# A fused block on eight cores: weight slots, quantization layout and engine duties rearranged

## The diff under test

The gate and up weights and the down weights get slots of their own: seven of 512 KB (three powers an item become two) and six of 256 KB. Columns are permuted so that one partition belongs to one quantization group for all four column blocks; so zeros and scales are held once, (128 x 512) each, not four times, and all loads of the quantized weight come in one piece after the other weights. All low parts and the scaling of q are VectorE's; GpSimd keeps the powers of -1/2 and of e and the addition of the bias. A chunk has 125 features, not 128. Chunk 0 is computed with tokens on the partitions, term by term as its pieces come, and is transposed afterwards. In the other steps the low part of the weights is used last. Down products come in groups of two chunks. The warming products have 512 columns.

```diff
-RAW_SLOTS = 4
+FFN = 1248
+FFN_CHUNKS = -(-FFN // P)
+FFN_ROWS = -(-FFN // FFN_CHUNKS)
+GU_RAW_SLOTS = 7
+THIRD_RAW_SLOTS = 6
 GU_SLOTS = 3
-DOWN_SLOTS = 5
+DOWN_SLOTS = 4
 H_SLOTS = 3
 GU_BANKS = 4
-DOWN_LAG = 2
 BRANCH_STEP = 2
-EARLY_ITEMS = 2
-WARM_PRODUCTS = 46
...
-        raw = sb("raw", [P, RAW_SLOTS, PER_ITEM * H], F32)
+        gu_raw = sb("gu_raw", [P, GU_RAW_SLOTS, RAW_W], F32)
+        third_raw = sb("third_raw", [P, THIRD_RAW_SLOTS, H], F32)
...
-        q_zero = sb("q_zero", [P, K, H], F32)
-        q_scale = sb("q_scale", [P, K, H], F32)
+        q_zero = sb("q_zero", [P, H], F32)
+        q_scale = sb("q_scale", [P, H], F32)
...
+        DOWN_AT = {}
+        for f in range(LAST_CHUNK):
+            DOWN_AT.setdefault(step_of(f | 1) + 2 if f | 1 < LAST_CHUNK else STEPS, []).append(f)
...
+            def load_gu(i):
+                slot = i % GU_RAW_SLOTS
+                if i >= GU_RAW_SLOTS:
+                    if i == GU_RAW_SLOTS:
                         sp.wait_ge(first_gu_lo, 2)
                     else:
-                        sp.wait_ge(gu_lo, min(before, STEPS - 1))
-                sp.dma_start(raw[:, slot, :], weights[i, :, :]).then_inc(raw_loaded[slot], 16)
-            def load_q(k):
-                per = P // QGROUP
-                sp.dma_start(q_val[:, k, :].bitcast(I32), q_w[k * P:(k + 1) * P, :]).then_inc(q_loaded[k], 16)
+                        sp.wait_ge(gu_lo, gu_lo_count(i - GU_RAW_SLOTS))
+                    if i - GU_RAW_SLOTS == BRANCH_STEP:
+                        sp.wait_ge(point_copied, 1)
+                        sp.wait_ge(minus_disc_ready, 1)
+                if i == BRANCH_STEP:
+                    sp.dma_start(gu_raw[:, slot, :], branch[:, :]).then_inc(gu_loaded[slot], 16)
+                else:
+                    sp.dma_start(gu_raw[:, slot, 0:GUW], pairs[i - 2 - (i > BRANCH_STEP), :, :]) \
+                        .then_inc(gu_loaded[slot], 16)
+            def load_third(i):
+                slot = i % THIRD_RAW_SLOTS
+                if i >= THIRD_RAW_SLOTS:
+                    sp.wait_ge(third_lo, i - THIRD_RAW_SLOTS + 1)
+                sp.dma_start(third_raw[:, slot, :], thirds[i, :, :]).then_inc(third_loaded[slot], 16)
+            def load_q():
+                sp.dma_start(q_val[:, :, :].rearrange("p k n -> p (k n)").bitcast(I32), q_w[:, :]) \
+                    .then_inc(q_loaded, 16)
                 for dst, src in ((q_zero, q_zeros), (q_scale, q_scales)):
-                    sp.dma_start(dst[:, k, :], src[k * per:(k + 1) * per, :].unsqueeze(1)
-                                 .to_broadcast([per, QGROUP, H])).then_inc(q_loaded[k], 16)
+                    groups = src.shape[0]
+                    sp.dma_start(dst[:, :], src.unsqueeze(1).to_broadcast([groups, P // groups, H])) \
+                        .then_inc(q_loaded, 16)
             for i in range(TILES):
                 sp.dma_start(X[:, i, :], x[i * P:(i + 1) * P, :]).then_inc(x_loaded[i], 16)
-            sp.dma_start(raw[:, 0, 0:H], weights[0, :, 0:H]).then_inc(first_gu_loaded, 16)
-            sp.dma_start(raw[:, 0, H:GUW], weights[0, :, H:GUW]).then_inc(raw_loaded[0], 16)
-            for i in range(1, EARLY_ITEMS):
-                sp.dma_start(raw[:, i, 0:GUW], weights[i, :, 0:GUW]).then_inc(raw_loaded[i], 16)
-            for i in range(EARLY_ITEMS):
-                sp.dma_start(raw[:, i, GUW:], weights[i, :, GUW:]).then_inc(early_third_loaded[i], 16)
-            for i in range(EARLY_ITEMS, ITEMS):
-                load_item(i)
-                if i == EARLY_ITEMS:
-                    sp.dma_start(lp[:, :], local_point.unsqueeze(1)).then_inc(point_loaded, 16)
-                    sp.dma_start(disc[:, :], discount.unsqueeze(0).to_broadcast([P, POWERS - 1])) \
-                        .then_inc(discount_loaded, 16)
-                if Q_STEP <= i < Q_STEP + K:
-                    load_q(i - Q_STEP)
-                if i == ITEMS - 1:
-                    sp.dma_start(bias_sb[:, :], bias.unsqueeze(0).to_broadcast([P, H])) \
-                        .then_inc(bias_loaded, 16)
+            for i in range(2):
+                sp.dma_start(gu_raw[:, i, 0:H], first[2 * i, :, :]).then_inc(half_loaded[i], 16)
+                sp.dma_start(gu_raw[:, i, H:GUW], first[2 * i + 1, :, :]).then_inc(gu_loaded[i], 16)
+            for i in range(2, PAIRS):
+                load_gu(i)
+                if 0 <= i - 2 < STEPS:
+                    load_third(i - 2)
+            load_q()
+            sp.dma_start(bias_sb[:, :], bias.unsqueeze(0).to_broadcast([P, H])).then_inc(bias_loaded, 16)
...
-            def split_h(f):
-                pool.wait_ge(h_hi, f + 1)
-                pool.tensor_tensor(hT[:, f % H_SLOTS, 1, :], h[:, f % 2, :],
-                                   hT[:, f % H_SLOTS, 0, :].bitcast(F32), ALU.subtract).then_inc(h_lo, 1)
-            def scale_q(k):
-                pool.wait_ge(q_sub, k + 1)
-                pool.tensor_tensor(q_val[:, k, :], q_val[:, k, :], q_scale[:, k, :], ALU.mult) \
-                    .then_inc(q_mul, 1)
             for i in range(TILES):
                 inv_std(i)
-            for half in range(2):
-                pool.wait_ge(gu_hi, half + 1)
-                cols = slice(half * H, (half + 1) * H)
-                pool.tensor_tensor(gu_w[:, 0, 1, cols], raw[:, 0, cols], gu_w[:, 0, 0, cols].bitcast(F32),
-                                   ALU.subtract).then_inc(first_gu_lo, 1)
-            pool.wait_ge(discount_loaded, 16)
-            pool.tensor_scalar(minus_disc[:, :], disc[:, :], -1.0, None, ALU.mult).then_inc(minus_disc_ready, 1)
+            pool.wait_ge(gu_loaded[BRANCH_STEP], 16)
+            pool.tensor_copy(lp[:, :], gu_raw[:, BRANCH_STEP, POINT:DISCOUNT]).then_inc(point_copied, 1)
+            pool.tensor_scalar(minus_disc[:, :], gu_raw[:, BRANCH_STEP, DISCOUNT:RAW_W], -1.0, None, ALU.mult) \
+                .then_inc(minus_disc_ready, 1)
             pool.wait_ge(minus_disc_ready, 1)
             pool.tensor_tensor(coef[:, :], e_base[:, :], minus_disc[:, :], ALU.pow).then_inc(coef_ready, 1)
-            for s in range(1, STEPS + 1):
-                if chunk_of(s - 1) is not None:
-                    split_h(chunk_of(s - 1))
-                if Q_STEP + 1 <= s < Q_STEP + 1 + K:
-                    scale_q(s - Q_STEP - 1)
...
+            def half_term(s, half, part, xT, first, last):
+                rows = rows_of(s)
+                for k in range(K):
+                    col = half * H + k * P
+                    mm = pe.matmul(gu_bank[s % GU_BANKS][0:rows, half * T:(half + 1) * T],
+                                   gu_w[:, s % GU_SLOTS, part, col:col + rows], xT[:, k, :],
+                                   start=(first and k == 0), stop=(last and k == K - 1))
+                return mm
...
+            def first_term(i, ks, part, xT, first=False, last=False):
+                for k in ks:
+                    mm = pe.matmul(first_bank[i][:, 0:2 * P], xT[:, k, token_tile(i)],
+                                   gu_w[:, 0, part, 2 * k * P:2 * (k + 1) * P],
+                                   start=(first and k == ks[0]), stop=(last and k == ks[-1]))
+                return mm
+            def first_gate_up():
+                near, far = range(K // 2), range(K // 2, K)
+                pe.wait_ge(xT_hi_ready[0][0], 1)
+                pe.wait_ge(gu_hi, 1)
+                first_term(0, near, 0, xT_hi, first=True)
+                pe.wait_ge(xT_lo_ready[0], 1)
+                first_term(0, near, 0, xT_lo)
+                pe.wait_ge(first_gu_lo, 1)
+                first_term(0, near, 1, xT_hi)
+                pe.wait_ge(xT_hi_ready[0][2], 1)
+                first_term(1, near, 0, xT_hi, first=True)
+                first_term(1, near, 1, xT_hi)
+                pe.wait_ge(xT_hi_ready[0][1], 1)
+                pe.wait_ge(gu_hi, 2)
+                first_term(0, far, 0, xT_hi)
+                first_term(1, far, 0, xT_hi)
+                pe.wait_ge(xT_lo_ready[0], 3)
+                first_term(0, far, 0, xT_lo)
+                first_term(1, near, 0, xT_lo)
+                pe.wait_ge(first_gu_lo, 2)
+                first_term(0, far, 1, xT_hi, last=True).then_inc(first_tile_done, 1)
+                first_term(1, far, 0, xT_lo)
+                first_term(1, far, 1, xT_hi, last=True).then_inc(gu_done, 1)
...
+            def turn_first_h():
+                pe.wait_ge(first_h_ready, 1)
+                pe.wait_ge(h_ready, 1)
+                for i in range(TILES):
+                    mm = pe.transpose(turn_bank[0][:, token_tile(i)], h[:, 0, token_tile(i)], ident[:, :])
+                mm.then_inc(first_h_turned, 1)
...
+                for half in range(2):
+                    if half == 0 or s == 1:
+                        pe.wait_ge(gu_hi, gu_hi_count(s, half))
+                    half_term(s, half, 0, xT_hi, True, False)
+                    half_term(s, half, 0, xT_lo, False, False)
```

(202 more changed lines are left out.)

245 lines of the change are left out of this document (97 added, 148 removed).

## What the kernel has to compute

```python
x = x + attn(layernorm(x))        # x: (4, 512, 512)
x = x + ffn(layernorm(x))

def attn(u):                      # S = 128, F = 1248, G = 6
    approx_up = u @ up_w.T
    delta = u @ gate_w.T - local_point
    keep = abs(delta) <= 2.5
    out = approx_up @ local_approx_output.T
    for m in 1..6:                # delta**m / m! by way of log and exp
        term = exp(log(abs(delta)) * m - discount_factor[m-1]) * (sign(delta) if m is odd else 1)
        out += (term * approx_up * (keep if m > 4 else 1)) @ fuse_weight[:, :, m-1].T
    return out + (silu(u @ ffn_gate_w.T) * (u @ ffn_up_w.T)) @ ffn_down_w.T

def ffn(u):                       # 512 x 512 weight, groups of 32 input features
    return u @ ((qweight - zeros) * scales).T + bias
```

## Where the time went without the edit

| what | before |
|---|---|
| median of 3 runs | 100.9 us (99.43 to 101.23) |
| span of the profiled execution, core 4, the slowest | 97.5 us |
| granted TensorE clock of core 4 | 0.877 |
| busy: TensorE, its weight loads | 78.7, 69.9 us |
| busy: VectorE, ScalarE, GpSimd | 57.5, 35.6, 31.5 us |
| DMA | 14.75 MB, mean 152 GB/s |
| share of transfers in the chain that ended last | 46% |

### Its profile

One profiled execution on the slowest core, in us unless ns is written; L12 is line 12 of the kernel. 1 busy time (PEld: TensorE's weight loads), 2 busy tenths in 40 slices (PEclk: granted clock), 3 DMA queues, 4 the chain that ended last, 5 costly groups with the idle time before them and its releaser, 6 DMA issues.

```text
span 97.1 us, 1259 instructions; the slowest of 8 cores (92.6 to 97.5 us)
## 1 busy us (share of the span) xinstructions
PE 78.7 (81%) x464; PEld 69.9 (72%) x464; DVE 57.5 (59%) x87; ACT 35.6 (37%) x65; POOL 31.5 (32%) x37
## 2 busy tenths in 40 slices
PE   5974999999999999991099919920839999999990
PEld 5953999989899999891079817910607778888880
DVE  0364867696699915910790099108999690816841
ACT  6025852783966409001800360049140820020300
POOL 3069107642041403200600074006766810070520
PEclk9999579999999999999755885999555599999999
DMA  0989949999996269327932999220000000000032
GB/s 33 280 214 295 351 166 386 316 324 299 296 276 146 103 203 257 129 104 213 251 101 96 247 292 258 104 100 20 0 0 0 0 0 0 0 0 0 0 146 70
DMA packets 5093, 14.75 MB, mean 152 GB/s; under 512 B 736, under 2 KB 992, under 8 KB 5088
## 3 DMA queue, kind: packets, MB, share of 16 engines
q1 hardware_dynamic: 5088, 14.69, 49.3%
HBM read 14.16 MB, written 0.52 MB: 151 GB/s over the span
## 4 chain that ended last, share of the span: by engine, by line
DMA 46%; PE 22%; DVE 13%; ACT 6%; SPq 5%; issue 3%; POOL 2%; DVEq 0%; ACTq 0%
DMA raw<-weights 46%; PE sum_bank L417 15%; PE gu_bank L499 6%; DVE gu_w L554 4%; ACT gu_w L326 3%; DVE down_w L564 3%; POOL hT L272 2%; DVE q_val L616 2%; ACT fuse_w L345 2%; DVE h L581 1%; DVE rT L611 1%; SPq L239 1%; SPq L235 1%; SPq L228 1%; DVE fuse_w L571 1%
## 5 line engine op out<-in xcount | busy, mean ns | idle before, releaser
L417 PE MATMUL sum_bank<-down_w,hT 128*128 128x512 f32 x60 | 21.3, 500 | 12.9 <-POOL hT L272 12.9
L272 POOL TENSOR_TENSOR hT<-h,hT 128x256 fp32r<-128x256 f32 x10 | 14.0, 1401 | 40.6 <-ACT hT L360 40.6
L464 PE MATMUL gu_bank<-xT_hi,gu_w 128*128 128x256 f32 x168 | 25.3, 296 | 1.2 <-ACT xT_hi L312 1.2
L417 PEld LDWEIGHTS sum_bank<-down_w,hT 128*128 128x128 f32 x60 | 13.7, 243 | 17.1 <-POOL hT L272 14.4
L464 PEld LDWEIGHTS gu_bank<-xT_hi,gu_w 128*128 128x128 f32 x168 | 24.0, 205 | 2.3 <-ACT gu_w L319 1.4
L554 DVE TENSOR_TENSOR gu_w<-raw,gu_w 128x1024 fp32r<-128x1024 f32 x10 | 12.2, 1224 | 18.2 <-ACT gu_w L326 18.2
L326 ACT ACTIVATE gu_w<-raw 128x1024 fp32r<-128x1024 f32 x10 | 10.6, 1058 | 21.1 <-DMA raw<-weights 21.1
L464 PE MATMUL gu_bank<-xT_lo,gu_w 128*128 128x256 f32 x84 | 14.1, 292 | 0.0
L464 PEld LDWEIGHTS gu_bank<-xT_lo,gu_w 128*128 128x128 f32 x84 | 12.3, 204 | 0.0
L417 PE MATMUL sum_bank<-fuse_w,rT 128*128 128x512 f32 x42 | 11.3, 424 | 0.0
L564 DVE TENSOR_TENSOR down_w<-raw,down_w 128x512 fp32r<-128x512 f32 x10 | 10.5, 1062 | 0.0
(11 more groups left out here) (59 smaller groups left out, 77.4 us busy)
## 6 DMA issues: line engine op xcount, KB each, us to landing
raw<-weights SPq DMA_DIRECT2D x11, 768.0 KB, 10.5
raw<-weights SPq DMA_DIRECT2D x4, 256.0 KB, 6.8
q_val<-q_w SPq DMA_DIRECT2D x4, 256.0 KB
q_zero<-q_zeros SPq DMA_DIRECT2D x4, 256.0 KB
q_scale<-q_scales SPq DMA_DIRECT2D x4, 256.0 KB
X<-x SPq DMA_DIRECT2D x2, 256.0 KB, 3.3
raw<-weights SPq DMA_DIRECT2D x1, 512.0 KB, 7.3
bias_sb<-bias SPq DMA_DIRECT2D x1, 256.0 KB, 14.6
```

The lines of the kernel that those rows point to most:

```text
L272: pool.tensor_tensor(hT[:, f % H_SLOTS, 1, :], h[:, f % 2, :], hT[:, f % H_SLOTS, 0, :].bitcast(F32), ALU.subtract).then_inc(h_lo, 1)
L417: mm = pe.matmul(ps, a, b, start=(first and j == 0), stop=(last and j == len(pairs) - 1))
L464: mm = pe.matmul(dst[half], gu_w[:, slot, part, col:col + P], xT[:, k, :], start=(t == 0 and k == 0), stop=(t == len(terms) - 1 and k == K ...
```

## On the chip

Run time went down by 18.2%.

The changed kernel takes 81.52 us, the median of 4 runs (81.43 to 81.72), beside 100.17 us for the kernel before (99.08 to 101.23): a ratio of 0.8175, 95% interval [0.8083, 0.8267]. Later runs of the same changed kernel took 75.25 us beside 101.22 (ratio 0.743, [0.7405, 0.7456]). Some executions of most kernels here are slower, with the cores of a die at a lower clock; the medians and ranges include them, the ratios and intervals leave them out.

The account below looks back on a forecast made before the run. The prediction took TensorE to be bounded by supply of weights; 97.5 - 11.2 (idle) - 4 (clock) - 3 (70 to 80 us) + 3 (VectorE) = 82.3 us of span, about 3 us more for runs: 85 us, range 80.5 to 91.5.

Parts of the forecast that it names:

- TensorE is starved by transfers, and will be full: From 40 to 70 us TensorE, busy only 6.34, 6.42 and 6.00 us per ten, waits for supply; weights then arrive ahead of it.
- 10 MB of weights in by 40 us at 290 GB/s: Weight transfers: some 10 MB at some 290 GB/s should be in by 40 us, ahead of TensorE.
- Its floor for TensorE: Check on TensorE's remaining work: 75 products in 10 us when full, only 127 left for the 40 us up to 80 us.
- The idle time of 11.2 us goes: TensorE from 40 to 70 us: earlier weights remove its 11.2 us of idle time.
- four combined slots and eight expanded loads: Weight queue: 768 KB slots free only when both parts are split; 256 KB zeros and scales loads queue between weights.
- The clock stays at 1.00 once TensorE is full: TensorE, 40 to 70 us: clock 1.00, where it was 0.69 and 0.67, shrinks 12.4 us of work to 8.5, 4 us less.
- 3 us are taken back by VectorE: VectorE takes over GpSimd's work, rises from 57.5 to about 65 us busy, and costs 3 us of the gain.
- its old price: VectorE: 0.33 us per 128x256 product, giving 3.3 us for low parts of h, 2.6 for scaling, 1.3 for first halves.
- the stretch from 70 to 80 us: TensorE there has 8.38 us of work at clock 0.62 and 1.6 us idle; some 3 us of that goes.
- The 3 us from the span to the run: Measured runs lie about 3 us above the profiled span, so 82.3 us becomes 85 us.
- The way to the slower side: VectorE's in-order queue stalls TensorE, clock 0.62 for the whole middle: some 20 us more, 103 us; chance of slower 0.03.

## Looking back

### Why the prediction was right

The main cause of the gain is the width of eight loads. In the kernel before, zeros and scales were loaded in patterns that begin with 4 rows, each repeated 32 times. While they ran, transfers were busy for a share of 0.27 and moved 99 GB/s, and the weights queued behind them; TensorE idled for 11.2 us between 40 and 70 us and its clock fell to half (0.50 from 58 to 62 us). With these loads in a wide form and nothing else changed, the kernel went from 101.4 to 83.7 us; with such narrow loads put into a form of the changed kernel it took 92.1 us, with the same bytes in wide loads 81.4, without either 74.8. The width is thus 17.7 of the 26.6 us by which the changed kernel (with four and four slots) leads at full clock on that chip. Of the rest, some 3 us are the place of the quantized weight in the queue, and some 4 to 5 the start. The prediction had these loads in the queue but saw only their bytes and their place, not their width.

**TensorE is starved by transfers, and will be full.** Right. It is busy for 95% of the span instead of 81%, and on the slowest core no wait of it on another engine is left but for the constant that it starts with. The prediction wanted 10 MB of weights in by 40 us at 290 GB/s; everything, the quantized weight included, was in by 44 us, at 331 GB/s from 30 to 40 us. Its floor for TensorE took unlike products for like: the 75 in 10 us are mostly of 256 columns, and of those with 512 columns that stand late, the changed kernel did 45 in 10 us (50 to 60 us, clock 1.00).

**The idle time of 11.2 us goes.** Right in size, and the reason was half right. The prediction named four combined slots and eight expanded loads. The slots are not it: with four and four slots in place of seven and six the changed kernel took 75.72 us beside 75.25, and with the four combined slots kept, but the loads wide and last, all that comes after the first four steps took 50.9 us beside 50.1. Whether more slots would have helped against narrow loads, no run shows. Nor was it GpSimd, for whose low parts of h TensorE waited 13.7 us before: with the loads wide and GpSimd as it was, 3.8 us were left. The loads are it, but less by their bytes than by using about a quarter of the transfer engines; bytes in a place ahead of the last weights cost 6.6 us when 2.1 MB were added, and moving all of the quantized weight behind the others (with its arithmetic) took the wide form from 83.7 to 80.4 us. Those two are from different chips, so the 3.3 us are rough; each chip ran the kernel before at 101.2 to 101.4 us.

**The clock stays at 1.00 once TensorE is full.** This step was wrong in all four executions of the result. Half clock went, but in the profiled one four of eight cores ran at 0.81 from 15 us on. Their mean clock was 0.848 and they took 79.2 to 79.8 us, the other four 72.5 to 73.6 us with the same program. In later runs all eight ran at 1.000 and the time was 75.25 us.

**3 us are taken back by VectorE.** Wrong: it took back nothing. I added the work at its old price to 57.5 us and got 65; VectorE is busy for 56.0 us, and on the slowest core TensorE waits for it only at the very start. The price itself was misread: 0.33 us is the piece of that product of 128x256 that lies in the chain, and the whole takes 0.41. The work that came over took 8.0 us (4.2 for low parts of h, 2.4 for the scaling, 1.4 for the first halves), not 7.2. But what VectorE had before got 9.5 us shorter: 3.7 us on the low parts of the down weights, 3.8 on centring and splitting the quantized weight, 2.0 on the powers and their sums. The low part of a down weight (128x512) took a median of 1.22 us before, while GpSimd was at work on h, and takes 0.68 us now. In the trace of before the 0.68 us also stand where GpSimd was idle; no run isolated it.

**The start was not in the sum.** TensorE is through with the first four steps and the down products of two chunks at 23.4 us, where it was at 26.6 us before; the chunk order, the smaller first loads and the down weights out of the way all changed there, and no run separates them. In the kernel with wide, late loads and the old start that point came at 25.9 to 29.1 us.

So the sum, 97.5 - 11.2 - 4 - 3 + 3 = 82.3 us of span, stands against 79.8 measured on a core at 0.81 and 73.5 on a core at 1.00. Down to the 73.5 us, the charge of 3 us for VectorE was not due, the start gave 3.2 us, and the stretch from 70 to 80 us was worth 4.8 us where 3 were counted (1.6 idle, and 3.2 for 8.38 us of work at 0.62). The lower clock gave back 6 to 7 us. The 3 us from the span to the run were 1.8 (81.56 beside 79.8).

That the time fell into the range of 80.5 to 91.5 us is in part luck: misses in both directions met. With the clock at 1.00, as the prediction had it, the same kernel took 75.25 us, which is below the range.

The way to the slower side, VectorE's queue as the limit with TensorE at 0.62, did not come about: from 20 to 60 us TensorE was busy throughout on all eight cores, at 0.81 or 1.00.

### To carry to other kernels

When an in-order queue feeds the critical engine, look at the busy share of the transfers beside their GB/s: a share that stands near a simple fraction (here 0.27) with a full queue means loads that run on a few transfer engines, and the outermost dimension of their pattern is the first thing to check. Once the loads were wide, more buffers gained nothing here; whether they would have hidden narrow ones, no run shows. What is wanted last belongs last in the queue. Once TensorE is full, its granted clock under load is part of the time, and can differ between the cores of one execution and between sets of runs; compare kernels with the clock of each core beside them.

### What was not expected of the hardware

**A third level of the clock, for pairs of cores.** Spans and clocks by core in the profiled execution of the result:

```profile
core 0: 79.2 us, clock 0.848
core 1: 79.4 us, clock 0.848
core 2: 72.8 us, clock 1.000
core 3: 72.5 us, clock 1.000
core 4: 73.6 us, clock 1.000
core 5: 72.5 us, clock 1.000
core 6: 79.8 us, clock 0.849
core 7: 79.6 us, clock 0.848
```

The low cores are neighbours: 0 and 1, 6 and 7. In the three other executions of the result they were 2 and 3 alone; 2 to 7; and 2, 3, 6 and 7. So each of the four has at least one pair, and its slowest core takes 79.6 to 79.9 us. Mean clocks like these also stand beside a pair in two executions of the kernel before with wide loads alone: 0.844 on cores 2 and 3, 0.830 and 0.843 on cores 4 and 5. The price is read from two groups of TensorE from 30 to 50 us: first core 6 at 0.81, then core 2 at 1.00 (busy us, mean ns).

```profile
L422 PE MATMUL sum_bank<-down_w,hT 125*128 125x512 f32 x24 | 6.6, 434 | 0.0
```

```profile
L422 PE MATMUL sum_bank<-down_w,hT 125*128 125x512 f32 x32 | 7.8, 392 | 0.0
```

By the chain of waits 12 such products take 3.15 us on core 6 of the result and 2.75 or 2.73 us in the later runs with all cores at 1.00, 15% more; 48 products of gate and up take 6.30 instead of 5.76 us, 9% more. Both are less than the 23% that a clock of 0.81 would give if it alone set the time; why, no run shows. The Trainium skill, "TensorE: Matmul & The Clock Gate", section "Seeing it yourself", tells of a peak-current limiter that takes a whole die to 13/16 of the clock once three of its cores run dense products. The level agrees, 0.81. That it takes the whole die does not, since cores 2 and 3 stayed at 1.000 beside 0 and 1, and in the later runs all eight cores kept 1.000 with the same products. What sets it off, and whether the chip has a part in it, no run here shows.

**VectorE beside GpSimd.** Taking the low parts of h, the scaling of q and two first halves off GpSimd and giving them to VectorE left VectorE's busy time lower, 56.0 instead of 57.5 us. The row of the low parts of the down weights before, and then the one after:

```profile
L564 DVE TENSOR_TENSOR down_w<-raw,down_w 128x512 fp32r<-128x512 f32 x10 | 10.5, 1062 | 0.0
```

```profile
L634 DVE TENSOR_TENSOR down_w<-third_raw,down_w 128x512 fp32r<-128x512 f32 x10 | 6.8, 684 | 0.0
```

The timeline of before ties the slow ones to GpSimd. Two low parts on VectorE, and the parts of h on GpSimd about them (start, length):

```profile
27.29 0.68 DVE L564 TENSOR_TENSOR down_w<-raw,down_w 128x512 fp32r<-128x512 f32 x1
...
29.69 1.23 DVE L564 TENSOR_TENSOR down_w<-raw,down_w 128x512 fp32r<-128x512 f32 x1
```

```profile
22.23 1.20 POOL L272 TENSOR_TENSOR hT<-h,hT 128x256 fp32r<-128x256 f32 x1 [1.41 <-ACT hT L360]
29.17 1.20 POOL L272 TENSOR_TENSOR hT<-h,hT 128x256 fp32r<-128x256 f32 x1 [5.74 <-ACT hT L360]
```

The one at 27.29 us has GpSimd idle beside it and takes 0.68 us; the one at 29.69 us begins while GpSimd is at work until 30.37 us, and takes 1.23. The eight cores of the kernel before and of its two forms with wide loads say the same without an exception: 72 low parts of down weights with no part of GpSimd beside them took 0.68 to 0.69 us, and 168 that began while GpSimd was at work on h took 1.21 to 1.24. The one that starts second seems to pay. The low parts of gate and up weights (128x1024) began before GpSimd's part in 168 cases, and took 1.21 to 1.23 us, as they did without it. That is traces read, not an experiment.
